# Attention loop: key and query copies moved ahead, last layer norm on VectorE, half of the masks added by VectorE

## What was changed

The mask of the second two units (`q == 1`, units 2 and 3) is no longer written by TensorE: VectorE adds it to the scores in PSUM ahead of the maxima, and waits for that addition. Ahead of the loop the copies of the last two pairs' keys come after one and two reciprocals instead of three, and the queries of pair `NP - 2` after two exponents instead of three. The statistics of layer norm 5 are taken pair by pair right after the residual, and its normalisation is done by VectorE's `layer_norm` (which subtracts the mean, so that GpSimd's two steps for the shift fall away) instead of ScalarE's `normalise`: group 0 at the end of turn 6, group 1 at the end of turn 8, and groups 2 and 3 behind the loop.

```diff
@@ TensorE: scores
                     for p in range(2):
-                        mm(ps[4 + 2 * q + p][0:L, 0:4 * L], identb[:], negd[:].rearrange("p a l -> p (a l)"),
-                           start=True, stop=False, skip_group_check=True)
+                        if q == 0:
+                            mm(ps[4 + p][0:L, 0:4 * L], identb[:], negd[:].rearrange("p a l -> p (a l)"),
+                               start=True, stop=False, skip_group_check=True)
...
-                                      col(kT[i][rows], 4 * q + a), start=False, stop=True, skip_group_check=True)
+                                      col(kT[i][rows], 4 * q + a), start=q == 1, stop=True, skip_group_check=True)
@@ ScalarE
             exponents(0, 1)
+            queries(NP - 2, 0)
             exponents(0, 2)
-            queries(NP - 2, 0)
...
-                if i in (5, 7):
-                    normalise(5, h_row, z, i // 2 - 2)
-            normalise(5, h_row, z, 2)
-            for g in range(3):
-                evacuate((0, 1, 6)[g], zT, z_tr[3], z_ev[3], g)
-            normalise(5, h_row, z, 3)
-            evacuate(7, zT, z_tr[3], z_ev[3], 3)
+            for g in range(G):
+                evacuate((0, 1, 6, 7)[g], zT, z_tr[3], z_ev[3], g)
@@ GpSimd: rsqrt
-                    if n > 0:
+                    if n not in (0, 5):
                         nc.gpsimd.tensor_scalar(shift[:, c], mv[:, c, 0], -1.0, None, ALU.mult)
...
-                    if n == 0:
+                    if n in (0, 5):
                         nc.gpsimd.tensor_tensor(rs[:, c], rv[:, c], C("mhalf", L), ALU.pow).then_inc(rstd[n], 1)
@@ VectorE
                 dve.wait_ge(sc4_mm, 4 * i + u + 1)
+                if u >= 2:
+                    sc = ps[4 + u][0:L, 0:4 * L].rearrange("p (a l) -> p a l", a=4)
+                    own(V.tensor_tensor(sc, sc, negd[:], ALU.add))
...
+            def pair_stats(i):
+
+                dve.wait_ge(h_l2, 2 * i + 2)
+                for b in (2 * i, 2 * i + 1):
+                    last = V.bn_stats(st[:, b, :], h[:, b, :])
+                own(last)
+                for b in (2 * i, 2 * i + 1):
+                    last = V.bn_aggr(mv[:, b, :], st[:, b, :])
+                if i % 2:
+                    last.then_inc(stats[5], 1)
...
             reciprocals(0, 0)
+            keys(NP - 2, 0)
             reciprocals(0, 1)
             reciprocals(0, 2)
-            keys(NP - 2, 0)
+            keys(NP - 1, 0)
             reciprocals(0, 3)
-            keys(NP - 1, 0)
...
                     residual_1(i - 2)
+                    pair_stats(i - 2)
...
                 output(i - 1)
-                if i >= 4 and i % 2 == 0:
-                    dve.wait_ge(h_l2, 2 * (i - 2))
-                    layer_stats(5, lambda b: h[:, b, :], None, (i // 2 - 2,))
+                if i in (6, 8):
+                    layer_norm(5, h, z, (i // 2 - 3,))
+            layer_norm(5, h, z, (2,))
             residual_1(NP - 1)
-            dve.wait_ge(h_l2, NB)
-            layer_stats(5, lambda b: h[:, b, :], None, (3,))
+            pair_stats(NP - 1)
+            layer_norm(5, h, z, (3,))
```

## What the kernel has to compute

```python
qkv = x @ w_qkv                                   # x: layer norm of h
scores = einsum('bhnd,bhmd->bhnm', q, k) * exp(temperature)
scores = where(eye(n, dtype=bool), finfo.min, scores)
attn = softmax(scores, axis=-1)
h = h + (einsum('bhnm,bhmd->bhnd', attn, v) joined over heads) @ w_out + b_out
h = h + ffn(layernorm(h))                         # (x - m) / sqrt(v + eps)
```

## Baseline

| what | value |
|---|---|
| median of 3 runs | 434.67 us (434.1 to 442.09) |
| the profiled execution's own time | 433.15 us |
| its span | 431.3 us |
| PE busy | 323.1 us (75%) |
| DVE busy | 238.4 us (55%) |
| ACT busy | 204.0 us (47%) |
| POOL busy | 161.3 us (37%) |

### Its profile

How to read it: one execution, slowest core, us unless ns; L and a number is a source line. 1 busy time by engine, 2 the same in 40 slices (tenths; PEclk the granted TensorE clock), 3 DMA queues, 4 the chain that set the end, 5 groups by cost and what they waited for, 6 DMA issues and landing times.

```text
span 431.3 us, 6867 instructions
## 1 busy us (share of the span) xinstructions
PE 323.1 (75%) x2321; PEld 254.6 (59%) x2322; DVE 238.4 (55%) x629; ACT 204.0 (47%) x570; POOL 161.3 (37%) x200
## 2 busy tenths in 40 slices
PE   0239699688236699996899578999996617989893
PEld 0129699644135555495798557887886503666663
DVE  5995856826933913445576345657655272444542
ACT  1423352275463263247466748887884102334331
POOL 0425730231854530019000304445353014667753
PEclk9999789969755699998899869999999556999998
DMA  8910000000000000000599980045902202122220
GB/s 299 404 28 2 0 1 2 2 1 0 0 0 2 0 0 0 2 0 2 125 158 185 180 102 2 2 170 222 315 2 56 64 1 73 48 62 71 63 57 5
DMA packets 26766, 29.18 MB, mean 68 GB/s; under 512 B 17138, under 2 KB 22229, under 8 KB 26224
## 3 DMA queue, kind: packets, MB, share of 16 engines
q1 hardware_dynamic: 24896, 24.75, 22.0%
q0 software_dynamic: 1840, 4.03, 3.4%
HBM read 21.72 MB, written 7.55 MB: 68 GB/s over the span
## 4 chain that ended last, share of the span: by engine, by line
PE 47%; DVE 21%; ACT 14%; POOL 8%; issue 5%; DMA 3%; POOLq 0%; DVEq 0%; ACTq 0%
PE ps L362 7%; ACT arena L927 6%; PE ps L566 5%; PE ps L722 3%; PE ps L514 3%; PE ps L574 3%; PE ps L537 3%; DMA arena<-rows,take 3%; PE ps L737 3%; ACT arena L786 3%; PE ps L606 2%; POOL rs L1022 2%; DVE arena L1163 2%; DVE st L1125 2%; PE ps L414 2%
## 5 line engine op out<-in xcount | busy, mean ns | idle before, releaser
L362 PE MATMUL ps<-cc,arena 123*123 123x123 f32 (+5 forms) x435 | 70.1, 299 | 59.9 <-ACT arena L786 22.4
L362 PEld LDWEIGHTS ps<-cc,arena 123*123 123x123 f32 (+5 forms) x435 | 55.7, 170 | 89.2 <-issue 46.4
L1080 POOL TENSOR_TENSOR arena<-arena,sums 123x492 f32<-123x492 f32 x32 | 32.2, 1006 | 77.2 <-DVE sums L1368 77.2
L927 ACT ACTIVATE arena<-ps,nmax 123x123 f32<-123x123 f32 x128 | 45.0, 393 | 12.7 <-DVE nmax L1363 12.7
L1016 POOL TENSOR_SCALAR shift<-mv 123x4 f32<-123x4 f32 x20 | 6.8, 341 | 94.6 <-DVE mv L1128 93.7
L786 ACT ACTIVATE arena<-arena,shift,rs 123x128 f32<-123x128 f32 x64 | 26.3, 483 | 19.9 <-POOL shift L1023 19.9
L974 ACT ACTIVATE arena<-ps 128x128 f32<-128x128 f32 x23 | 6.4, 278 | 56.9 <-PE ps L362 56.9
L1092 POOL DMA_INDIRECT arena<-rows,take x23 | 22.6, 984 | 26.7 <-DVE take L1464 20.0
L1102 POOL DMA_INDIRECT out<-arena,give x23 | 23.1, 1006 | 20.8 <-DVE arena L1488 15.1
L927 ACT ACTIVATION_READ_ACCUMULATOR arena<-ps,nmax 123x1 f32 x128 | 30.3, 237 | 0.0
L1479 DVE TENSOR_TENSOR arena<-ps,arena 128x512 f32<-128x512 f32 x23 | 15.9, 692 | 24.1 <-PE ps L722 23.5
(11 more groups left out here) (228 smaller groups left out, 794.3 us busy)
## 6 DMA issues: line engine op xcount, KB each, us to landing
arena<-fw SPq DMA_DIRECT2D x2, 2048.0 KB, 10.4
v_rows<-wb_sb SPq DMA_DIRECT2D x4, 960.0 KB
arena<-v_rows SPq DMA_DIRECT2D x4, 960.0 KB
arena<-fb SPq DMA_DIRECT2D x1, 2560.0 KB, 9.9
wb_sb<-wb SPq DMA_DIRECT2D x1, 2392.0 KB, 14.6
arena<-xT SPq DMA_DIRECT2D x4, 500.0 KB, 7.3
rows<-arena SPq DMA_DIRECT2D x8, 240.0 KB
arena<-wc SPq DMA_DIRECT2D x1, 832.0 KB, 8.4
```

The lines of the kernel that those rows point to most:

```text
L362: return nc.tensor.transpose(out, in_, ident[0:p, 0:p])
L927: last = fn(col(es[i % 2][u % 2], 4 * (u // 2) + a), ps[4 + u][0:L, a * L:(a + 1) * L], ACT.Exp, bias=nmax[:, u, a:a + 1], accum_out=sums[ ...
L1080: nc.gpsimd.tensor_tensor(half, half, sums[:, 2 * (i % 2) + 1, u, :, None].to_broadcast([L, 4, L]), ALU.mult).then_inc(es_n, 1)
```

## Expected

TensorE, ScalarE and VectorE were taken as nearly full in the attention loop, with VectorE's new serial chain lengthening it. 434.4 - 2.5 (ahead) + 2.7 (loop) - 1.1 (tail) gave about 433.5 us, range 429 to 437.5.

## Timing with the edit

New time over old: 0.9859, so faster.

| kernel | runs | median us | ratio to the kernel before (95% interval) |
|---|---|---|---|
| changed, first measurement | 4 | 432.87 (before: 434.63) | 0.9859 (0.9812 to 0.9907) |
| changed, measured again | 4 | 428.89 (before: 434.52) | 0.9865 (0.9791 to 0.9939) |

The change makes the kernel about 1.4% faster, 5.6 us by the medians of the second measurement. Two of the first four executions, at 436.0 and 437.6 us, ran at a lower mean TensorE clock (0.88 and 0.87 of full speed, against 0.89), and as the ratios leave such executions out, the profile shown here is not the first one, of the execution of 437.6 us, but one of the same changed kernel measured again (427.57 us).

A forecast was written before the change was run, and what follows sets the result against it.

The forecast's parts named there:

- the tail: Behind the loop: half the last statistics, two GpSimd steps and some of ScalarE's 1.65 us fall away; 1.1 us gained.
- this step of the prediction: Ahead of the loop: key copies start 1.3 us earlier, queries follow two exponents, first pair loses two masks; 2.5 us gained.
- The copies: Ahead of the loop: earlier key and query copies, and a projection that may keep more clock; 2.0 us gained in all.
- The first pair without two of its masks: First pair of sequences, at low clock: two masks fewer on TensorE give another 0.5 us.
- two such normalisations: In the tail: VectorE must first finish two other normalisations, each estimated at 1.4 us from ScalarE's 1.65.
- the loop's sum: Attention loop: VectorE's chain over six pairs costs about 1.6 us, one normalisation 1.1 more; 2.7 us lost.
- VectorE's new chain: In each loop turn: serial chain from masks and first scores to the weighted product's second half, 9.7 us per pair.
- the terms behind the additions: In VectorE's loop chain: three reciprocals 0.6 us, two copies 1.3, residual 0.5, statistics 0.65, weighted product's second half 1.2.
- The normalisation inside the loop: In the loop: one normalisation on VectorE, estimated at 1.4 us, costs 1.1 us more.
- The price of the mask additions: In the loop: two VectorE additions per pair, priced like same-size maxima at 0.60 us each, 1.4 in the chain.
- the strongest way to a slower kernel: VectorE's loop chain: additions of 0.9 us instead of 0.65 make every pair 10.3 us and the time 437 us.

## Looking back

### Why the prediction was wrong: a small gain in the loop was booked as a loss

I had forecast 433.5 us, no real change, within 429 to 437.5: 2.5 us gained ahead of the loop, 2.7 lost in it, 1.1 gained in the tail. The time fell from 434.5 to 428.9 us. Between marks that the traces of both kernels share, from the last query copies ahead of the first exponents to VectorE's first step behind the router, the kernel gained 2.69 us ahead of the loop and in its first turn, 0.88 in the loop and 2.27 in the tail, 5.84 together.

**The main cause of the gain is the order of the copies ahead of the loop.** TensorE had waited 4.50 us for VectorE's copies of one pair's keys before its last projection; in the new order it waits 3.37. With the old order put back into the changed kernel the time rose from 428.89 to 432.13 us, and with the new order alone in the kernel before it fell from 434.32 to 432.06: 2.3 to 3.2 us, about half of the whole. The projection starts 1.6 to 1.9 us earlier; how long it then takes goes with TensorE's clock (4.44 us in the changed kernel, 5.28 in it with the old order, 2.98 with the new order alone). The mechanism of this step of the prediction was right. That its sum of 2.5 us came out at 2.69 is in part luck. The copies were booked at 2.0 us, some of it for a projection at a better clock, and between these two traces they gave 1.66: 1.60 from the earlier start, and 0.06 from the projection, which had taken 4.50 us. The first pair without two of its masks was booked at 0.5 us and gave 1.0, as these masks had taken 1.01 us at half clock.

**The second part is the layer norm.** In the tail, from the last residual to VectorE's first step behind the router, the time fell from 9.55 to 7.24 us (326.47 to 333.71 after the change). The timeline before:

```profile
330.00 0.49 DVE L1385 TENSOR_TENSOR arena<-ps,arena 123x128 f32<-123x128 f32 x2 [0.84 <-PE ps L645]
...
339.55 0.29 DVE L1429 TENSOR_TENSOR sm<-ps,wb_sb 123x128 f32<-123x128 f32 x1 [7.37 <-PE ps L684]
```

Along the steps of the last four sequences this is 0.52 us from statistics of two sequences instead of four, 0.79 from GpSimd without the shift, 0.53 from the normalisation (1.11 us on VectorE, 1.64 on ScalarE) and 0.47 in the transposes and the router behind it. In the kernel before, another branch was as long: the chain that ended last went through ScalarE's normalisation of the four sequences ahead of these (from 331.20) and the router's products behind it, which kept TensorE until 336.1 us, when the last normalisation had been done for 0.3 us. VectorE now normalises those four sequences early, so both branches became shorter. I had let the last residual wait for two such normalisations, at an estimated 1.4 us each. They take 2.14 us for both, and run while TensorE projects: the last residual starts 3.39 us behind the output copy, as against 3.35 before. So the tail gave 2.27 instead of 1.1 us. With the layer norm alone as before, the kernel took 430.66 us, 1.8 more than the changed one; the intervals of the two ratios overlap, so this part rests on the traces.

**The step that failed is the loop's sum.** I had VectorE's new chain at 9.7 us per turn; it is 9.21. The mechanism was right: a turn is now paced by VectorE, and with all masks moved there it went to 10.24 us though TensorE had less to do. Mis-sized were the terms behind the additions. The two reciprocals and the copy between the maxima and the residual were priced at 1.05 us and took 0.73; the reciprocal and copy behind the statistics, 0.85, took 0.63; the residual, 0.5, took 0.41; only the statistics took more, 0.76 instead of 0.65. I had added up recorded durations, but an instruction that need not wait starts before the recorded end of the one in front. In the timeline of the turn:

```profile
282.52 0.67 DVE L1362 TENSOR_REDUCE nmax<-ps 123x4 f32<-123x492 f32 x1
...
283.11 0.67 DVE L1361 TENSOR_TENSOR ps<-ps,negd 123x492 f32<-123x492 f32 x1
...
283.81 0.67 DVE L1362 TENSOR_REDUCE nmax<-ps 123x4 f32<-123x492 f32 x1
...
284.40 0.17 DVE L1367 RECIPROCAL sums<-sums 123x4 f32<-123x4 f32 x1
...
284.48 0.64 DVE L1371 COPY arena<-ps 123x492 f32<-123x492 f32 x1
```

A mask addition starts 0.59 us behind the start of a maximum that is recorded as 0.67, and a copy 0.08 behind the start of a reciprocal recorded as 0.17, while the maximum that waits for the addition starts 0.70 behind it. The Trainium skill has this for what it calls an instruction that is not held (VectorE: DVE Perf Modes, The DRAIN you can't avoid): "A next op that is not held starts earlier". The 0.59 us behind a maximum of 0.67 agrees.

Half a microsecond in each of six turns is 3 us, and it turned the loop's sign: at 9.21 us the new chain just equals TensorE's 9.20 of before, and the two turns that had taken 10.04 us fell to 9.21. The normalisation inside the loop cost 0.75 us, not 1.1, since it runs beside TensorE's first scores. The sum itself was also 0.2 us off: six turns of 9.7 us are 58.2, 1.4 more than the 56.8 of before, and 1.6 was booked.

The price of the mask additions was right: with the maxima 3.8 us were forecast and 3.8 measured, an addition 0.67, so that additions of 0.9 us, the strongest way to a slower kernel, did not come. The Trainium skill's formula for an fp32 addition of two tensors (VectorE: DVE Perf Modes, The TRN2 errata), (N+151)/0.96 ns, which the page bears out for 512 and 2048 columns, gives an estimate of 670 ns for 492. The trace agrees, though one input and the result lie in PSUM here.

**What the masks brought: nothing that can be measured in the time.** With all masks back on TensorE the kernel took 429.28 us against 428.89, and the two ratios' intervals overlap. In the loop, where all four kernels ran at full clock, moving them did gain: 0.76 us in the changed kernel (62.36 against 63.12), 0.52 beside the old layer norm (62.72 against 63.24), as a turn was VectorE's at 9.21 us instead of TensorE's at 9.37. In these two traces of the changed kernel the part ahead of the loop took 0.71 us of it back: the additions delay the key copies, TensorE waits 3.37 us instead of 2.59, and its projection took 4.44 us instead of 2.98, more than the 1.01 us that two masks less save in the first pair. That the longer wait lowered the clock is not shown by these two traces alone.

The error in the loop (2.7 us booked as lost, 0.9 gained) is 3.6 us and that in the tail 1.2; together they make up nearly all of it. Left open is how much of the 2.3 to 3.2 us for the copies is the earlier start alone and how much the clock: the clock's places moved from run to run, and no run here held them fixed.

### What to carry to other kernels

When work is moved between engines that are both nearly full, add up the new chain by start-to-start distances from the trace, not by recorded durations: an error of 0.1 us per step decides the sign over many turns. Look for the branch beside a piece of work before pricing it: a pair's statistics of 0.77 us cost 0.16 in the shadow of transposes and a product, and a block for two pairs 0.8 to 1.0 ahead of the maxima. A copy that the fullest engine waits for belongs ahead of all that can be done while that engine runs again.

### What the runs showed that was not expected

TensorE's clock fell to half at places that differed between two executions of one kernel. In code that the change doesn't touch, from 66 to 84 us, the changed kernel was granted 0.53 in one profile and 1.00 in another. With 0.53 the stretch that the change touches started 8.4 us later, more than the whole gain of the change. Traces of such kernels are best compared between marks inside the stretch that a change touches.

A shorter wait can pay twice, but need not. In the eight traces the last projection ahead of the loop took 2.98 us behind a wait of 2.59 us (two traces, granted clock 1.00), 4.21 to 4.44 behind 3.36 or 3.37 (three traces, 0.65 to 0.67) and 4.50 to 5.28 behind 4.50 to 4.98 (three traces, 0.53 to 0.64). From the kernel before to the changed one, 1.1 us less of wait made the projection only 0.06 us shorter.
